# A selective-scan block on one core: LayerNorm statistics to ScalarE, the output gate to ScalarE and GpSimd

### What does this kernel compute?

```python
ada = silu(c) @ ada_w.T + ada_b
shift, scale, gate = split(ada, 3, axis=1)
xn = layernorm(x, ln_g, ln_b) * (1 + scale[:, None, :]) + shift[:, None, :]
x_in, z = split(xn @ in_proj_w.T, 2, axis=-1)              # 1024 channels each
u = silu(causal_conv(x_in, conv_w, taps=4) + conv_b)
dt_r, B, C = split(u @ x_proj_w.T, [64, 80], axis=-1)      # 16 states
dt = softplus(dt_r @ dt_proj_w.T + dt_proj_b)
h = h * exp(dt * -exp(A_log)) + (dt * u) * B               # per step, channel and state
y = (sum over states of h * C) + u * D_param
return x + gate[:, None, :] * ((y * silu(z)) @ out_proj_w.T)
```

### What was edited?

The mean and the sum of squares of each row go to ScalarE (an activation that also sums along the row), and so do the small steps behind them. ScalarE copies each out_proj piece from PSUM to SBUF, one step after it was made; GpSimd multiplies the copy by the gate, and adds the residual one operation later than before. VectorE's softplus sum `make_dt` is placed ahead of the third state quarter's scan, ScalarE's softplus ahead of the next step's decays, and its last decays ahead of the second of those. The loads of gate and residual and the store of the result change places in SyncE's order.

```diff
             def rstd_of(g):
+                for b in range(BG):
+                    nc.scalar.activation(scrap[:, :], x_ln[:, b, :], ACT.Square, bias=nmean[:, b:b + 1],
+                                         accum_out=ssq[:, b:b + 1]).then_inc(s_ssq, 1)
...
+            def mean_of(g):
+                for b in range(BG):
+                    nc.scalar.activation(scrap[:, :], x_ln[:, b, :], ACT.Copy,
+                                         accum_out=sums[:, b:b + 1]).then_inc(s_sum, 1)
+                nc.scalar.activation(nmean[:, :], sums[:, :], ACT.Copy, scale=-1.0 / D).then_inc(s_nmean, 1)
...
+            def copy_out(g, m):
+                need(act, s_oc, NP * g + m + 1)
+                need(act, s_res, NP * g + m - 1)
+                nc.scalar.activation(gated[:, m % 2, :], ps_zo[:, 0:HD], ACT.Copy).then_inc(s_ocp, 1)
...
             def step(g, par, m):            # ScalarE
+                if m == 0 and exists(g - 2):
+                    copy_out(g - 2, 3)
+                if m > 0 and exists(g - 1):
+                    copy_out(g - 1, m - 1)
...
+                item(g, par, m, 2, softplus)
                 item(g, par, m, 1, decays, 0, 0)
-                item(g, par, m, 2, softplus)
+                item(g, par, m, 0, last_decays, 1)
                 item(g, par, m, 1, decays, 0, 1)
-                item(g, par, m, 0, last_decays, 1)
                 item(g, par, m, 1, decays, 0, 2)
+                if m == 2 and exists(g + 3):
+                    mean_of(g + 3)
...
             def step(g, par, m):            # VectorE
-                    if k == 1 and stats:
-                        aggregate()
                     item(g, par, m, 0, scan_unit, k, 1)
                     item(g, par, m, 0, input_terms, k, 2)
+                    if k == 1:
+                        item(g, par, m, 2, make_dt)
                     item(g, par, m, 0, scan_third, k, 0)
                     item(g, par, m, 0, scan_third, k, 1)
-                    if k == 0 and stats:
-                        statistics(g + 3, 0)
-                        statistics(g + 3, 1)
-                    if k == 1:
-                        item(g, par, m, 2, make_dt)
-                        if exists(g - 1):
-                            apply_gate(g - 1, m)
...
-                if stats:
-                    negate_mean(g + 3)
...
+            def apply_gate(g, m):           # GpSimd
+                need(pool, s_ocp, NP * g + m + 1)
+                nc.gpsimd.tensor_tensor(gated[:, half, :], gated[:, half, :], gate[:, b, half * HD:(half + 1) * HD],
+                                        ALU.mult).then_inc(s_og, 1)
...
             def step(g, par, m):            # GpSimd
                 item(g, par, m, 0, weight_states, 0)
+                if m == 0 and exists(g - 2):
+                    apply_gate(g - 2, 3)
+                if m > 0 and exists(g - 1):
+                    apply_gate(g - 1, m - 1)
+                item(g, par, m, 0, weight_states, 1)
                 if m == 0 and exists(g - 2):
                     add_residual(g - 2, par, 3)
                 if m > 0 and exists(g - 1):
                     add_residual(g - 1, 1 - par, m - 1)
-                for i in (1, 2, 3):
+                for i in (2, 3):
                     item(g, par, m, 0, weight_states, i)
```

More of the change, by code:

```diff
@@ L99, in mamba_block @@
         x_ln = sb("x_ln", [P, BG, D])
-        st6 = sb("st6", [P, BG, 6])
-        mv = sb("mv", [P, BG, 2])
+        scrap = sb("scrap", [P, D])
+        sums = sb("sums", [P, BG])
+        nmean = sb("nmean", [P, BG])
+        ssq = sb("ssq", [P, BG])
         rstd = sb("rstd", [P, BG])
@@ L183, in mamba_block @@
         s_xl = sem("x_loaded")
-        s_st = sem("stats_taken")
-        s_var = sem("var_ready")
+        s_sum = sem("row_sums")
+        s_nmean = sem("minus_mean_ready")
+        s_ssq = sem("square_sums")
         s_lnv = sem("ln_var")
@@ L229, in mamba_block @@
         s_oc = sem("out_proj_piece")
+        s_ocp = sem("out_proj_copied")
         s_og = sem("gated_out")
@@ L359, in step @@
                     load_c(g, par, 3)
-                if m == 0 and exists(g - 2):
-                    store_out(g - 2, par)
-                if m == 0 and exists(g):
+                if m == 0 and exists(g - 1):
+                    load_gate(g - 1)
+                if m == 2 and exists(g):
                     load_residual(g, par)
@@ L377, in step @@
                 item(g, par, m, 2, store_dtx, 0)
-                if m == 3 and exists(g):
-                    load_gate(g)
+                if m == 0 and exists(g - 2):
+                    store_out(g - 2, par)
             over_groups(eng, step)
@@ L475, in in_proj_z @@
                     need(pe, s_sz, M)
-                    need(pe, s_og, M - NP)
+                    need(pe, s_ocp, M - NP)
                 e = 2 * m + a
@@ L505, in out_proj @@
                     need(pe, s_sz, all_of(NP * (g + 1) + m + 1, NP * G))
-                    need(pe, s_og, NP * g + m)
+                    need(pe, s_ocp, NP * g + m)
                 if begins(g) and m == 0 and part == 0:
@@ L572, in _ @@
         def _(act):
+            def mean_of(g):
+                need(act, s_xl, 16 * (g + 1))
+                need(act, s_nmr, BG * g)
+                for b in range(BG):
+                    need(act, s_sum, BG * g + b)
+                    nc.scalar.activation(scrap[:, :], x_ln[:, b, :], ACT.Copy,
+                                         accum_out=sums[:, b:b + 1]).then_inc(s_sum, 1)
+                need(act, s_sum, BG * (g + 1))
+                nc.scalar.activation(nmean[:, :], sums[:, :], ACT.Copy, scale=-1.0 / D).then_inc(s_nmean, 1)
             def rstd_of(g):
-                need(act, s_var, g + 1)
+                need(act, s_nmean, g + 1)
                 need(act, s_xhat, BG * g)
-                nc.scalar.activation(rstd[:, :], mv[:, :, 1], ACT.Ln, bias=eps_t[:, 0:1]).then_inc(s_lnv, 1)
+                for b in range(BG):
+                    need(act, s_ssq, BG * g + b)
+                    nc.scalar.activation(scrap[:, :], x_ln[:, b, :], ACT.Square, bias=nmean[:, b:b + 1],
+                                         accum_out=ssq[:, b:b + 1]).then_inc(s_ssq, 1)
+                need(act, s_ssq, BG * (g + 1))
+                nc.scalar.activation(rstd[:, :], ssq[:, :], ACT.Ln, scale=1.0 / D, bias=eps_t[:, 0:1]).then_inc(s_lnv, 1)
                 need(act, s_lnv, g + 1)
                 nc.scalar.activation(rstd[:, :], rstd[:, :], ACT.Exp, scale=-0.5).then_inc(s_rstd, 1)
+                need(act, s_rstd, g + 1)
+                for b in range(BG):
+                    nc.scalar.activation(nmr[:, b:b + 1], nmean[:, b:b + 1], ACT.Copy,
+                                         scale=rstd[:, b:b + 1]).then_inc(s_nmr, 1)
             def normalize(g):
-                need(act, s_nmr, g + 1)
+                need(act, s_nmr, BG * (g + 1))
                 for b in range(BG):
@@ L679, in _ @@
             act.wait_ge(s_eps, 1)
+            mean_of(0)
             rstd_of(0)
@@ L729, in _ @@
             v = nc.vector
[L731 to L747, removed]
             def make_dt(g, par, m):
@@ L814, in gate_y @@
                                 ALU.mult).then_inc(s_yz, 1)
[L816 to L823, removed]
             v.memset(eps_t[:, :], EPS).then_inc(s_eps, 1)
@@ L828, in _ @@
             v.memset(xdbl[RB:P, :, :], 1.0).then_inc(s_padded, 1)
-            for b in range(BG):
-                statistics(0, b)
-            dve.wait_ge(s_st, BG)
-            aggregate()
             dve.wait_ge(s_small, 16 * SMALL)
             v.tensor_scalar(adb[:, KD:2 * KD], adb[:, KD:2 * KD], 1.0, None, ALU.add).then_inc(s_adb1, 1)
-            dve.wait_ge(s_var, 1)
-            negate_mean(0)
             dve.wait_ge(s_ada_tr, 1)
@@ L854, in step @@
             def step(g, par, m):
-                stats = m == 3 and exists(g + 3)
                 for k in (0, 1):
@@ L858, in step @@
                     item(g, par, m, 0, scan_unit, k, 0)
-                    if k == 1 and stats:
-                        need(dve, s_st, BG * (g + 4))
-                        need(dve, s_nmr, g + 3)
                     item(g, par, m, 0, input_terms, k, 1)
@@ L919, in mark_starts @@
                 nc.gpsimd.memset(dtx[:, 0, :].rearrange("p (c t) -> p c t", t=S)[:, :, 0:1], FAR).then_inc(s_dtz, 1)
+            def apply_gate(g, m):
+                b, half = divmod(m, 2)
+                if m == 0:
+                    need(pool, s_gl, 16 * (g + 1))
+                need(pool, s_ocp, NP * g + m + 1)
+                nc.gpsimd.tensor_tensor(gated[:, half, :], gated[:, half, :], gate[:, b, half * HD:(half + 1) * HD],
+                                        ALU.mult).then_inc(s_og, 1)
             def add_residual(g, par, m):
@@ L994 @@
     arrays = {name: np.ascontiguousarray(a) for name, a in arrays.items()}
-    nc = bacc.Bacc("TRN2", target_bir_lowering=False, num_devices=1)
```

(1 more changed line is left out.)

### Where does the old version spend its time?

The page is one execution under the profiler, slowest core; times in us unless marked ns, Lnnn a source line. Parts: engine busy times, 40 slices in busy tenths (PEclk is TensorE's granted clock), DMA queues, the critical chain, the costliest instruction groups (busy, mean ns, idle before and its releaser), DMA issues.

```text
span 3809.9 us, 60180 instructions
## 1 busy us (share of the span) xinstructions
PE 3126.3 (82%) x18424; PEld 2004.9 (53%) x18424; DVE 3533.3 (93%) x2866; ACT 2766.7 (73%) x5775; POOL 3242.2 (85%) x1668
## 2 busy tenths in 40 slices
PE   7778888888888888888888888888888888888876
PEld 4545555555555555555555555555555555555534
DVE  0699999999999999999999999999999999999997
ACT  5677777777777777777777777777777777767766
POOL 0688888888888888888888888888888888888996
PEclk9899999999999999999999999999999999999977
DMA  4333333333333333333333333333333333233331
GB/s 164 107 113 118 115 110 119 123 119 113 114 116 112 127 120 114 110 117 115 125 115 120 107 115 121 125 113 123 106 113 123 122 115 124 102 116 118 117 118 63
DMA packets 203786, 442.30 MB, mean 116 GB/s; under 512 B 18721, under 2 KB 106017, under 8 KB 203522
## 3 DMA queue, kind: packets, MB, share of 16 engines
q1 hardware_dynamic: 203522, 438.75, 33.3%
HBM read 353.62 MB, written 85.07 MB: 115 GB/s over the span
## 4 chain that ended last, share of the span: by engine, by line
POOL 41%; issue 30%; DVE 16%; PE 6%; DMA 4%; SPq 1%; ACT 1%; POOLq 1%; DVEq 0%; ACTq 0%
POOL h L895 32%; DVE h L773 6%; POOL dbu L904 5%; DVE ps_dbu L763 4%; DMA c_bc<-bc_rows 3%; POOL dtx L910 3%; DVE h L800 3%; DVE h L786 2%; PE ps_cvdt L430 1%; PE ps_zo L510 1%; PE ps_in L416 1%; POOLq L237 1%; POOL x_res L926 1%; PE ps_sum L496 1%; SPq L313 1%
## 5 line engine op out<-in xcount | busy, mean ns | idle before, releaser
L895 POOL TENSOR_TENSOR h<-h,c_bc 128x1024 f32<-128x1024 f32 x1024 | 2411.6, 2359 | 427.5 <-DVE h L786 307.0
L654 ACT ACTIVATE dec<-rep,a_neg 128x256 f32<-128x256 f32 x3072 | 1303.2, 495 | 599.8 <-DVE h L773 582.7
L773 DVE TENSOR_TENSOR_SCAN h<-dec,ps_dbu 128x1024 f32<-128x1024 f32 x512 | 1169.4, 2284 | 38.3
L496 PE MATMUL ps_sum<-h,fold 128*32 128x256 f32 x8192 | 667.4, 398 | 482.6 <-POOL h L895 477.8
L763 DVE TENSOR_TENSOR ps_dbu<-rep,ps_b 128x1024 f32<-128x1024 f32 x768 | 943.7, 1229 | 29.9
L786 DVE TENSOR_TENSOR_SCAN h<-dec,ps_dbu 128x512 f32<-128x512 f32 x512 | 596.9, 1207 | 30.9 <-issue 3.9
L496 PEld LDWEIGHTS ps_sum<-h,fold 128*32 128x32 f32 x8192 | 162.6, 109 | 871.1 <-POOL h L895 763.8
L430 PE MATMUL ps_cvdt<-xs,taps 128*128 128x256 f32 x2048 | 517.3, 395 | 121.7 <-DVE dtx L753 118.2
L904 POOL TENSOR_TENSOR dbu<-rep,b_bc 128x1024 f32<-128x1024 f32 x256 | 605.2, 2364 | 0.0
L667 ACT ACTIVATE ps_dbu<-rep,a_neg 128x256 f32<-128x256 f32 x1024 | 445.8, 468 | 217.4 <-DVE h L786 208.9
L800 DVE TENSOR_TENSOR_SCAN h<-ps_dbu,dbu 128x512 f32<-128x512 f32 x512 | 594.9, 1203 | 1.7 <-ACT ps_dbu L667 1.6
(11 more groups left out here) (77 smaller groups left out, 1921.4 us busy)
## 6 DMA issues: line engine op xcount, KB each, us to landing
rep<-dtx_rows SPq DMA_DIRECT2D x512, 512.0 KB, 4.8
dtx_rows<-dtx SPq DMA_DIRECT2D x512, 128.0 KB
x_ln<-x SPq DMA_DIRECT2D x32, 512.0 KB, 6.5
c_bc<-bc_rows SPq DMA_DIRECT2D x128, 128.0 KB, 5.1
x_res<-x SPq DMA_DIRECT2D x32, 512.0 KB, 3.7
gate<-gate_rows SPq DMA_DIRECT2D x32, 512.0 KB, 6.2
out<-x_res SPq DMA_DIRECT2D x32, 512.0 KB, 4.3
w_in<-in_wt SPq DMA_DIRECT2D x2, 2048.0 KB, 15.5
```

What stands on the lines that cost most here:

```text
L496: last = nc.tensor.matmul(ps_y[j * CB:(j + 1) * CB, a * T:(a + 1) * T], fold[:, :], h[:, i % NH, j, :], start=False, stop=(n == QN - 1))
L654: last = nc.scalar.activation(dec[:, n, j, :], rep[:, k, 0, j, :], ACT.Exp, scale=a_neg[:, 2 * m + k, j, n:n + 1])
L773: v.tensor_tensor_scan(h[:, n, :, :].rearrange("p c t -> p (c t)"), dec[:, n, :, :].rearrange("p c t -> p (c t)"), ps_dbu[:, :], 0.0, ALU. ...
L895: nc.gpsimd.tensor_tensor(hb, hb, c_bc[:, n, :][:, None, :].to_broadcast([P, NB, T]), ALU.mult).then_inc(s_hc, 1)
```

### How fast was the old version?

| | |
|---|---|
| median of three runs | 3810.69 us (3809.88 to 3810.73) |
| the profiled execution | 3811.77 us, span 3809.9 us |
| VectorE (DVE) busy | 3533.3 us, 93% |
| GpSimd (POOL) busy | 3242.2 us, 85% |
| TensorE (PE) busy | 3126.3 us, 82% |
| ScalarE (ACT) busy | 2766.7 us, 73% |
| chain that ended last, by engine | POOL 41%, issue 30%, DVE 16%, PE 6%, DMA 4% |

### What was expected?

The prediction took VectorE to set the pace, busy 107.8 of 112 us. From 3810.7 us it took 125 us for work removed from VectorE and added 16 us of new waits: 3702 us, range 3672 to 3765 us.

### Faster or slower?

Faster: a run takes 2.8% less time than it did.

The changed kernel takes 3704.46 us (median of four runs, 3701.91 to 3706.61) against 3810.29 us. The ratio is 0.9722, with a 95% interval of 0.9705 to 0.9739: 106 us, or 2.8%, faster. The prediction was 3702 us with 3672 to 3765 us as the range.

The account below looks back on a forecast made before the run.

Parts of the forecast that it names:

- VectorE as the pace: Steady stretch of 112 us: VectorE sets the pace, busy 107.8 us; GpSimd, busy 98.9 us, only follows it.
- 125 us for the operations taken off VectorE: VectorE, 32 groups: removed gate products, row statistics, aggregations and small product save 3.9 us a group, nearly all on the path.
- the first term: The saving on VectorE from the operations removed there: 3.9 us a group, 125 us over 32 groups.
- 16 us of new waits: Group start: ScalarE's squares and small steps may hold up the last decays and VectorE's scan, 0.5 us a group.
- GpSimd with 2 us to spare: GpSimd in the stretch: 2.9 us more a group makes about 102 us against VectorE's 104; it still fits.
- The rival: GpSimd becomes the pace; added products paid in full, 94 us, about 3905 us, half 3858; slower by over 0.2%: 0.07.
- the 0.61 us that it was priced at: VectorE, once a group: the statistics' small product, counted at 610 ns within the 3.9 us saved.

### Why the total came out right, and two of its steps did not

The kernel became 106 us faster (3810.3 to 3704.5 us, ratio 0.9722 with 0.9705 to 0.9739 as its interval), and the forecast was 3702 us. The main cause is that VectorE, which set the pace before and still does, has less to do in every group: a steady group fell from 114.8 to 110.9 us. Built up part by part, the statistics moved to ScalarE alone gave 41 us (3769.8 us); the new order on top gave 53 us (3717.0 us); the gate product moved on top of that gave 12.5 us (3704.5 us).

That the sum still came out within 3 us is luck: the work taken off VectorE was priced 32 us too high, and an effect of the new order that was not priced at all gave back 26 us.

**VectorE as the pace: right.** The forecast took the large GpSimd share of the chain of waits for work that follows VectorE, and not for a second limit. VectorE is busy for 108.0 us of a steady 112 us after the change and was for 107.8 us before. GpSimd's share of the chain even rose from 41% to 56%; yet with its gate product cut to 4 columns, which takes 68 us from GpSimd and nothing from VectorE, the kernel gained only 10 us.

**125 us for the operations taken off VectorE: the step that failed.** It added up the lengths of the records (four gate products, two statistics, two aggregations and one small product, 3.9 us a group) and put nearly all of it on the path. By the starts of the same VectorE operation in successive steps, the gate product is worth 0.33 us a step instead of 0.41 (27.68 us with it, 27.35 without), and the statistics 1.6 us a group instead of 2.3 (29.50 against 27.91 us for the step with and without them). That is 4 x 0.33 + 1.6 = 2.9 us a group, 93 us over 32 groups. Neighbouring records overlap, and the two aggregations lay in a gap of 0.12 us between an input term and the scan that reads it, which was idle anyway.

**The order: not priced at all.** VectorE's softplus sum in its new place, between an input term and the scan that reads it, fills such a gap of 0.12 us and overlaps the term by 0.09 us. With this sum alone put back behind that scan, the kernel was 25.8 us slower (3730.2 us). This made up for most of the 32 us that were too many in the first term. The Trainium skill, page "VectorE: DVE Perf Modes", section "The DRAIN you can't avoid", says that after a VectorE operation the next one does not start until the pipe is empty, but that a next one that is not held starts earlier. The trace shows such an earlier start: the softplus sum, which reads nothing that the input term wrote, starts 0.09 us before the term's record ends, and the scan, for which the program waits for the term, starts 0.12 us after that end.

**16 us of new waits, by ScalarE's statistics ahead of the last decays: right that there would be little, wrong in the place.** VectorE waited for ScalarE's last decays for 1.9 us in the whole run, and for ScalarE's softplus for 6.2 us in the steady 3300 us; ScalarE itself gained 131.9 us of work, or 4.1 us a group, as forecast. The moved gate product has another price: GpSimd's weighted states, and so TensorE's sums, come late once a group. VectorE waits 30.7 us for them in the steady 3300 us after the change, 14.6 us with the product on GpSimd cut to 4 columns, and 0.4 us with the gate product back on VectorE. The kernel before had 32.9 us of such waits, so the net change there is near nil, and it is the order's gain that the gate product gave back. A longer drain took 7 us (24.0 to 31.1 us from VectorE's last product of the summed states to the end). So 93 us of work and 26 us by the order, less 7 us of drain, make 112 us against 106 us measured; the first and last groups gained less than a steady one.

**GpSimd with 2 us to spare: right.** The forecast said 102 us of 112 at the old pace; at the new pace it was 105.3 us (102 x 114.8 / 110.9 is 105.4), and the added product took the 0.74 us that the residual sum had shown. That it fits on the average did not make the move free, as the 30.7 us above show. The rival, 3858 to 3905 us with GpSimd as the pace, did not come. The Trainium skill, page "Perfetto Trace Analysis", section "Optimizing Scalar/DVE Operations", warns that moving work between GpSimd and VectorE might not help, as they share a read port. Here VectorE's scan took a mean of 2284 ns and its input term 1229 ns both before and after, so no run shows a cost of that kind for these two.

**What was not foreseen: the parts do not add up.** The new order with the work left where it was is 22 us slower than before (3833.9 us), and the full change with the statistics alone put back is 135 us slower than with them moved (3839.1 us). In the new order ScalarE does eight decays instead of four ahead of the reciprocal deviation, and VectorE's small product that closes the statistics waits 2.0 us for it, then runs 1.6 instead of 0.6 us; the step with the statistics costs 4.7 to 5.0 us more than one without, where it cost 1.6 us in the old order. There, that wait is nil in the steady part. So the new order is only good once VectorE no longer asks ScalarE for a result in mid-step, while moving the statistics gained 41 us without it.

What stays open: with the gate product on VectorE, the new order took the wait for TensorE's sums from 32.9 to 0.4 us with the statistics moved, and to nothing with the statistics left in place. Which of its moves did that (VectorE's softplus sum, ScalarE's softplus or last decays, the residual sum, the loads and the store) was not tried. With the gate product on GpSimd, VectorE's softplus sum in its old place raised this wait from 30.7 to 42.6 us. The gate product moved alone, in the old order, was not tried either.

### What carries over to other kernels?

Size an operation on the engine that sets the pace by how much earlier its successor starts without it, not by the length of its record; two neighbouring steps of the trace, one with it and one without, show this directly. Where a scan reads what the operation ahead of it wrote, an independent operation put between them comes at a discount: the same work in another place was worth 0.2 us a step here, 26 us in all with what it changed in the waits. And before an engine is asked for a value in mid-step, look at what its fixed order puts ahead of that value: a good order for one assignment of work was a loss for another.

### What did the runs show of the hardware?

VectorE's product of two 128x2 operands, both in SBUF, ends with whatever GpSimd is running: at 1498.41 us with a GpSimd operation that ends at 1498.39 us before the change, and at 1509.62 with one that ends at 1509.60 us in the new order alone, so its record grew from 0.62 to 1.64 us although it does the same. In all 30 records of the kernel before, and all 29 of the new order alone, that start while a GpSimd operation runs, it ends within 0.03 us of that operation's end; in the few at the start of the kernels with none running, it takes 0.16 us. So most of the 0.61 us that it was priced at was such a wait. The Trainium skill, page "SBUF — State Buffer", section "SBUF: two separate sides", has the mechanism: a VectorE operation with two SBUF inputs and a GpSimd operation that reads SBUF take one pair of ports as an exclusive lock, and the later one blocks. The traces agree with it, as these ends show; and the large VectorE operations of this kernel, which read one operand from PSUM, kept their lengths (2284 and 1229 ns) beside a GpSimd that was busy for 105 of 112 us.

ScalarE's table loads with nothing behind them can set the end of a kernel: each took 1.28 us, and eight of them, held back by ScalarE's last copy, fill the 10.3 us from 3691.90 to 3702.2 us of a span of 3702.5 us. No run left them out; by an estimate from the issue of the last store, which came 3.2 us ahead of the end in the kernel before, they cost some 5.8 us.
